# Attention: one table of 24 half steps orders all engines, and a batch's output is made in single-bank pieces over six groups

### Which function is being tuned?

```python
q = (x @ Wq.T + bq).reshape(B, S, H, 2 * hd).transpose(0, 2, 1, 3)
...
a1 = jax.nn.softmax(s1, axis=-1)
a2 = jax.nn.softmax(s2, axis=-1)
lam = LAMBDA_INIT + jnp.exp(jnp.sum(lq1 * lk1, -1)) - jnp.exp(jnp.sum(lq2 * lk2, -1))
attn = a1 - lam.astype(dtype)[None, :, None, None] * a2
out = jnp.einsum('bhqk,bhkd->bhqd', attn, v)
rms = jnp.mean(out * out, axis=-1, keepdims=True)
out = out * jax.lax.rsqrt(rms + EPS)
out = out * head_norm_w[None, :, None, :]
...
return out @ Wo.T + bo
```

### Which lines change?

One table, `STEPS`, now says for each half step what is done and in which order: m a maximum, s the scores and their exponentials, v half a block of products with the values, x a diagonal mask, r and R the rows on TensorE and ScalarE, L their split on GpSimd, h and H the transposes of heads and the copy out of them, d the denominators, A the sum of heads, o and O the two copies out of bank 7. All engines walk through it. Maxima, products and masks stand at other half steps than before, some half steps hold two maxima or two products, and others none; the units of the maximum come in another order. The number of each kind in a group stays as it was (19 m, 20 v, 8 x).

A batch's output no longer takes turns of the bank pairs. It is cut into four joins and four output pieces of one bank each, which take turns with the scores in banks 4, 5 and 6; they lie at half steps 12 and 18 of the groups w = 8b + 9 and 8b + 10 (joins) and at half step 12 of the four groups after these (output), with the sums, moments and normalisations beside them. The squares and means are also cut into pieces. For the last batch the old functions stay, in the next stage.

```diff
+    STEPS = (
+        "rRsmm", "svm", "svvmOx", "smLv", "sxhH", "s", "s", "smv", "smv", "smxv", "sxmvovm", "sv", "sdmm",
+        "sv", "smv", "smv", "sAmv", "smvmx", "svm", "svm", "svxxv", "s", "sx", "sv",
+    )
     last = lambda i, y: (i, y, 128 * (i // 4 * 4), 128 * (i % 4 + 1))
-    left = [[(i, y, 0, 512)] for i in range(4, 8) for y in HALF]
-    right = [[last(i, y)] for i in (3, 7) for y in HALF]
-    shorter = [[last(i, y)] for i in (2, 6) for y in HALF]
-    short = [[last(i, y) for y in HALF] for i in (1, 5)] + [[last(i, y) for y in HALF for i in (0, 4)]]
-    placed = dict(zip((5, 9, 13, 15, 16, 19, 21, 22), left)) | dict(zip((0, 2, 8, 10), right))
-    placed |= dict(zip((1, 6, 14, 18), shorter)) | dict(zip((11, 12, 3), short))
-    units = [placed[s] for s in sorted(placed)]
-    unit_of = {s: u for u, s in enumerate(sorted(placed))}
-    weighted = {5: (0, 0), 6: (0, 1), 7: (1, 0), 8: (1, 1), 9: (2, 0), 10: (3, 0)} | {13 + k: (4 + k // 2, k % 2) for k in range(10)}
-    weighted |= {23: (9, 0), 24: (9, 1), 25: (10, 0), 26: (11, 0)}
+    some = [[(i, y, 0, 512)] for i in range(4, 8) for y in HALF] + [[last(i, y)] for i in (3, 7, 2, 6) for y in HALF]
+    some += [[last(i, y) for y in HALF] for i in (1, 5)] + [[last(i, y) for y in HALF for i in (0, 4)]]
+    units = [some[k] for k in (15, 18, 12, 10, 1, 7, 6, 16, 0, 9, 8, 17, 2, 13, 3, 4, 5, 14, 11)]
+    halves = [(0, 0), (0, 1), (1, 0), (1, 1), (2, 0), (3, 0)] + [(4 + k // 2, k % 2) for k in range(12)] + [(10, 0), (11, 0)]
+    OVER = 3
+    diagonal = (0, 1, 2, 3, 8, 9, 10, 11)
...
+    joined = {(1, 12): 0, (1, 18): 1, (2, 12): 2, (2, 18): 3}
+    put_out = {(3, 12): 0, (4, 12): 1, (5, 12): 2, (6, 12): 3}
+    added = {(3, 13): 0, (4, 13): 1, (5, 13): 2, (6, 13): 3}
+    rooted = {(4, 15): 0, (6, 15): 1}
+    normed = {(4, 17): 0, (4, 19): 1, (6, 17): 2, (6, 19): 3}
+    squared = {(0, 16 + i): i for i in range(8)}
+    scaled = {(1, 2 + i): i for i in range(8)}
+    all_squared = (1, 1)
+    meant = {(0, 18): 0, (0, 20): 1, (0, 22): 2, (1, 0): 3}
...
+    def steps():
+
+        for w in range(-2, 32):
+            nth = dict.fromkeys("mvx", 0)
+            for s in range(24):
+                for c in STEPS[s]:
+                    k = nth.get(c, 0)
+                    nth[c] = k + 1
+                    yield w, s, c, k
+                if w > 7:
+                    yield w, s, "end", (w % 8, s)
+                elif w >= 0:
+                    yield w, s, "end", None
...
+    def single(key, sem, value):
+        bank = singles[len(single_turns) % 3]
+        single_turns[key] = (bank, single_freed.get(bank))
+        single_freed[bank] = (sem, value)
...
+    for w, s, c, k in steps():
+        b = w // 8 - 1
+        if c == "m" and w + 2 < 32:
+            turn(("max", w + 2, k), S.mx, NU * (w + 2) + k + 1)
+            if w < 0 and k == NU - 1:
+                turn(("rows", w + 2), S.mhi, w + 3)
+        if c == "r" and 1 <= w < 31:
+            turn(("rows", w + 1), S.mhi, w + 2)
+        if c == "h" and w >= 1:
+            turn(("heads", w - 1), S.ohs, w)
+        if c == "s" and w >= 0:
+            for i in scores_of(w, s):
+                single(("score", i), S.ex, i + 1)
+        if c == "end":
+            if k in joined:
+                single(("join", b, joined[k]), S.pj, 4 * b + joined[k] + 1)
+            if k in put_out:
+                single(("out", b, put_out[k]), S.op, 4 * b + put_out[k] + 1)
             if s in joins.get(w, ()):
                 turn(("matrix", joins[w][s]), M.clo, 2 * joins[w][s] + 2)
...
+        def join_part(b, j):
+            kb, _ = single_turns["join", b, j]
+            c = slice(512 * (j // 2), 512 * (j // 2) + 512)
+            e.wait_ge(S.pe_pj, 4 * b + j + 1)
+            e.wait_ge(S.ms, 4 * b + 4)
+            e.activation(OTT[:, j % 2, c], PS[:, kb, :], ACT.Copy).then_inc(S.pj, 1)
...
+        def add_out(b, q):
+            kb, _ = single_turns["out", b, q]
+            xs = X[:, 8 * b + 2 * q:8 * b + 2 * q + 2, :]
+            e.wait_ge(S.pe_op, 4 * b + q + 1)
+            e.wait_ge(S.bo, b + 1)
+            e.tensor_tensor(xs, xs, PS[:, kb, :].rearrange("p (i d) -> p i d", i=2), ALU.add).then_inc(S.op, 1)
+
+        def moments(b, q):
+            c, t0 = 2 * (q % 2), 8 * b + 2 * q
+            e.wait_ge(S.op, 4 * b + q + 1)
+            a = layernorm_stats(e, own.dve, K.ST[:, c:c + 2, :], K.MV[:, c:c + 2, :], [X[:, t0 + i, :] for i in HALF])
+            if q % 2:
+                a.then_inc(S.mv4, 1)
+
+        def norm_two(b, q):
+            e.wait_ge(S.rs4, 2 * b + q // 2 + 1)
+            for i in HALF:
+                x, c = X[:, 8 * b + 2 * q + i, :], 2 * (q % 2) + i
+                a = e.tensor_scalar(x, x, K.MV[:, c, 0:1], K.RS[:, c:c + 1], ALU.subtract, ALU.mult)
+            if q % 2:
+                a.then_inc(S.xd, 1)
...
+        def join_part(b, j):
+            kb, free = single_turns["join", b, j]
+            k, h = j % 2, j // 2
+            e.wait_ge(*free)
+            e.wait_ge(S.osc1, 8 * b + 4 * h + 4)
+            for i in QUAD:
+                a = e.transpose(PS[:, kb, 128 * i:128 * i + 128], OA[b % 2][:, 4 * h + i, 128 * k:128 * k + 128], K.IDN[:])
+            a.then_inc(S.pe_pj, 1)
+
+        def out_part(b, q):
+            kb, free = single_turns["out", b, q]
+            e.wait_ge(*free)
+            e.wait_ge(S.pj, 4 * b + 2 * (q // 2) + 2)
+            e.wait_ge(S.hnw, 2)
+            for i in HALF:
+                t = 2 * q + i
+                for k in HALF:
+                    a = e.matmul(PS[:, kb, 256 * i:256 * i + 256], OTT[:, k, 128 * t:128 * t + 128], WO1[:, k, :], start=k == 0, stop=k == 1)
+            a.then_inc(S.pe_op, 1)
...
+        def next_half(n):
+            j, half = halves[n % 20]
+            products(12 * (n // 20) + j, half)
+
+        for w, s, c, k in steps():
+            if c == "m" and w + 2 < 32:
+                maximum(w + 2, k)
+                if w < 0 and k == NU - 1:
+                    put_rows(w + 2)
+            if c == "s" and w >= 0:
+                scores(w, s)
+            if c == "v" and 20 * w + k >= OVER:
+                next_half(20 * w + k - OVER)
+            if c == "r" and 1 <= w < 31:
+                put_rows(w + 1)
+            if c == "h" and w >= 1:
+                pe_heads(e, w - 1)
+            if c == "end":
+                b = w // 8 - 1
                 if s in join_half.get(w, ()):
                     matrix(*join_half[w][s])
-                if tail(w) is not None:
-                    b = tail(w)
-                    if s == 9:
-                        pe_join(e, b)
-                    if s in (12, 17):
-                        pe_out(e, b, s // 17)
-            if w < 0:
-                put_rows(w + 2)
-        for s in (24, 25, 26):
-            products(372 + weighted[s][0], weighted[s][1])
+                if k in joined:
+                    join_part(b, joined[k])
+                if k in put_out:
+                    out_part(b, put_out[k])
+        for k in range(OVER):
+            next_half(640 - OVER + k)
```

More of the change, by code:

```diff
@@ L1750, in attention, with scores_of @@
     exps_to = lambda m: first_exp[12] * (m // 12) + first_exp[m % 12]
-    def tail(w):
-        return (w - 9) // 8 if w >= 9 and w % 8 == 1 else None
+    joined = {(1, 12): 0, (1, 18): 1, (2, 12): 2, (2, 18): 3}
[19 more added lines that the diff above has]
+                    yield w, s, "end", None
     turns = {}
     freed = {}
+    single_turns = {}
+    single_freed = {}
+    singles = (4, 5, 6)
     joins = {30: {s: (s - 7) // 5 for s in (7, 12, 17)}, 31: {12: 3}}
     join_half = {w: {s + i: (2 * y + i // 2, i % 2) for s, y in joins[w].items() for i in QUAD} for w in joins}
+    def scores_of(w, s):
+        j = s // 2
+        first = exps_to(12 * w + j)
+        if heads_two[j]:
+            return () if s % 2 else (first, first + 1)
+        return first + 2 * (s % 2), first + 2 * (s % 2) + 1
+    def single(key, sem, value):
+        bank = singles[len(single_turns) % 3]
+        single_turns[key] = (bank, single_freed.get(bank))
+        single_freed[bank] = (sem, value)
     def turn(key, sem, value, bank=None):
@@ L1907, in pool @@
         low_rows(1)
[L1908 to L1925, removed]
+        for w, s, c, k in steps():
+            if c == "L" and 1 <= w < 31:
+                low_rows(w + 1)
+            if c == "x" and w >= 0:
+                m = 12 * w + diagonal[k]
+                e.wait_ge(S.ex, exps_to(m + 1))
+                e.affine_select(out=E[:, m % NE, :, 0:128], in_=E[:, m % NE, :, 0:128], pattern=[[0, 4], [1, 128]],
+                                compare_op=ALU.is_ge, fill=0.0, base=0, channel_multiplier=-1).then_inc(S.sel, 1)
+            if c == "A" and w >= 1:
+                add_heads(w - 1)
+            if c == "end" and k in squared:
+                square(w // 8 - 1, squared[k])
+            if c == "end" and k in scaled:
+                scale(w // 8 - 1, scaled[k])
```

(111 more changed lines are left out.)

109 lines of the change are left out of this document (26 added, 83 removed).

### Where does the old version spend its time?

One profiled execution on the slowest core, in us unless ns is written; L12 is line 12 of the kernel. 1 busy time (PEld: TensorE's weight loads), 2 busy tenths in 40 slices (PEclk: granted clock), 3 DMA queues, 4 the chain that ended last, 5 costly groups with the idle time before them and its releaser, 6 DMA issues.

```text
span 2442.5 us, 50583 instructions
## 1 busy us (share of the span) xinstructions
PE 2217.5 (91%) x17816; PEld 1367.4 (56%) x17816; DVE 1581.1 (65%) x2653; ACT 1244.2 (51%) x2537; POOL 713.6 (29%) x797
## 2 busy tenths in 40 slices
PE   7999999889999999976866999899989998999998
PEld 5777777556666666655652333333333334347887
DVE  3556666643333333338999888788878887844878
ACT  6666665213433322323322778777767876774110
POOL 1222322102333333325553232422232342223000
PEclk9999999999999999988885999999999999999999
DMA  4223334651222222232431011010001100210000
GB/s 170 87 87 103 114 113 164 207 200 32 53 36 38 38 36 38 38 98 97 164 141 41 28 48 39 30 43 33 32 25 52 37 28 28 63 37 1 18 26 27
DMA packets 89900, 164.19 MB, mean 67 GB/s; under 512 B 15952, under 2 KB 64080, under 8 KB 88000
## 3 DMA queue, kind: packets, MB, share of 16 engines
q1 hardware_dynamic: 76032, 142.20, 16.9%
q0 software_dynamic: 13632, 18.77, 4.8%
HBM read 99.91 MB, written 60.49 MB: 66 GB/s over the span
## 4 chain that ended last, share of the span: by engine, by line
PE 54%; DVE 11%; ACT 6%; issue 5%; DMA 2%; SPq 0%; POOL 0%; ACTq 0%; DVEq 0%
PE PS L2169 10%; PE PS L1404 8%; PE PS L58 6%; PE PS L60 6%; PE PS L59 6%; PE PS L2232 6%; PE PS L2193 4%; ACT E L1983 4%; DVE NM L2079 3%; PE PS L2188 2%; PE PS L1389 2%; DVE X L2416 2%; DVE TT L1597 2%; PE PS L2123 1%; PE PS L2144 1%
## 5 line engine op out<-in xcount | busy, mean ns | idle before, releaser
L2079 DVE TENSOR_REDUCE NM<-PS 128x2 f32<-128x1024 f32 (+3 forms) x608 | 679.9, 1160 | 138.2 <-PE PS L2193 131.9
L1983 ACT ACTIVATE E<-PS 128x512 f32<-128x512 f32 (+2 forms) x1280 | 626.1, 560 | 206.7 <-PE PS L2232 194.9
L2169 PE MATMUL PS<-E,VP 128*32 128x256 f32 (+1 forms) x5120 | 370.8, 371 | 0.5 <-ACT OT L2010 0.5
L1916 POOL TENSOR_SCALAR_AFFINE_SELECT E<-E 128x512 f32<-128x512 f32 x256 | 162.5, 635 | 411.7 <-ACT E L1983 411.6
L1201 DVE SCALAR_TENSOR_TENSOR XIL<-PS,XSC,XIH 128x128 f16<-128x128 f32 x142 | 43.2, 346 | 335.4 <-ACT XIH L997 335.4
L2232 PE MATMUL PS<-QK 50*128 50x512 f16 (+3 forms) x1152 | 214.2, 329 | 16.2 <-ACT E L1983 16.0
L1032 ACT ACTIVATE HB<-PS 128x768 f32<-128x768 f32 x71 | 57.6, 811 | 300.8 <-PE PS L1389 300.8
L2169 PEld LDWEIGHTS PS<-E,VP 128*32 128x32 f32 x5120 | 108.4, 109 | 161.0 <-issue 117.3
L1404 PE MATMUL PS<-WALL,HB 128*128 x852 | 195.7, 379 | 1.0 <-ACT HB L1032 1.0
L2193 PE MATMUL PS<-QK 48*128 48x512 f16 (+3 forms) x1152 | 180.6, 344 | 9.6 <-DVE NM L2079 9.0
L941 POOL DMA_INDIRECT XB<-x_normed,IDX x71 | 71.1, 1001 | 364.9 <-DVE GAT L1217 315.5
(11 more groups left out here) (347 smaller groups left out, 4178.6 us busy)
## 6 DMA issues: line engine op xcount, KB each, us to landing
parts<-PP SPq DMA_DIRECT2D x32, 512.0 KB, 3.0
WIN<-in_we SPq DMA_DIRECT2D x16, 768.0 KB, 5.2
QK<-parts SPq DMA_DIRECT2D x96, 128.0 KB
WALL<-pairs_of_weights SPq DMA_DIRECT2D x7, 1536.0 KB
pairs_of_weights<-WPH SPq DMA_DIRECT2D x16, 384.0 KB, 2.3
pairs_of_weights<-WPL SPq DMA_DIRECT2D x16, 384.0 KB, 3.2
WALL<-in_we SPq DMA_DIRECT2D x8, 768.0 KB
QK<-parts SPq DMA_DIRECT2D x96, 64.0 KB
```

What stands on the lines that cost most here:

```text
L1916: e.affine_select(out=E[:, m % NE, :, 0:128], in_=E[:, m % NE, :, 0:128], pattern=[[0, 4], [1, 128]], compare_op=ALU.is_ge, fill=0.0, base ...
L1983: e.activation(dst, src, ACT.Exp, scale=unit).then_inc(S.ex, 1)
L2079: e.tensor_reduce(dst, src, AX, ALU.max).then_inc(S.mx, 1)
L2169: a = e.matmul(PS[32 * jj:32 * jj + 32, 7, 512 - n + c0:512 - n + c1], VP[b % 2][:, kt, 17 * hd:17 * hd + 32], E[:, m % NE, jj, c0:c1], st ...
```

### How fast was the old version?

| | |
|---|---|
| median of 3 runs | 2443.26 us (2440.05 to 2448.67) |
| profiled execution | 2444.31 us, span 2442.5 us |
| TensorE matmul, busy | 2217.5 us (91%) |
| VectorE, busy | 1581.1 us (65%) |
| ScalarE, busy | 1244.2 us (51%) |
| GpSimd, busy | 713.6 us (29%) |

### What happened to the run time?

The kernel now needs 3.6% less time.

The changed kernel takes 2359.34 us (median of 4 runs, 2356.93 to 2361.77) beside 2445.97 us for the kernel before on the same chip: a ratio of 0.9643, 95% interval 0.9621 to 0.9665. That is 13 us under the low end of the predicted range.

The account below looks back on a forecast made before the run. No single engine was taken as full; in-order waits between TensorE, bank pairs and exponentials bound the group. Gains of 42 and 4 us summed to 46, near 2398 us; forecast 2403 us, 8 in 10 between 2372 and 2440 us.

Parts of the forecast that it names:

- VectorE has 4.4 us of gaps a group, in-order waits make them: Groups between head transposes: 26.16 us long, VectorE busy 21.82 us, about 4.4 us going into in-order waits.
- A third of the gaps goes, 1.3 us a group, 42 us in all: Each group: an estimated third of the 4.4 us of gaps goes, to about 24.9 us, 42 us over 32 groups.
- The gain comes from moving the maxima away from the head transposes: Bank pairs at the head transposes: less often held by a copy ScalarE does late; part of the 1.3 us a group.
- The output goes from 13.4 to 12 us extra a batch, 4 us in all: Groups carrying a batch's output: output in pieces cuts the extra from 13.4 to about 12 us, 4 us over three batches.
- In-order waits tend to come back elsewhere: Whole kernel: waits returning elsewhere move the forecast from near 2398 us to 2403 us.
- Half steps without a maximum starve VectorE: Groups, with the borrowed score bank stalling exponentials: 1 us a group more, about 2475 us; chance of slower 0.14.

### Why was the prediction right in direction and too small in size?

**The main cause.** TensorE runs its queue in order and feeds two engines, ScalarE by scores and VectorE by maxima, and the change put that queue into an order that leaves both with less to wait for, with the same work. In a plain group before, ScalarE waited 4.8 us for scores and VectorE 4.3 us for maxima; after, 1.2 and 1.6 us, and the group went from 26.16 to 23.33 us. The new order with the old output took 2377.4 us, the output in pieces with the old order 2444.1 us, beside 2448.2 us before.

No single edit of the order carries this. In the new table, with all else kept, the maxima put ahead of the scores inside each half step gave 26.1 us a group (2428.9 us), the maxima put back at their old half steps, ahead of the scores, 26.8 us (at a granted clock of 1.00), the products and masks put back 25.8 us, the rows and head transposes put back 24.3 us. Scores first alone, in the old order, gave 25.18 us and 2419.9 us, 1.0 of the 2.8 us. How the parts work on one another stays open. One way is seen where two maxima stood together ahead of the scores in the new table: TensorE waited 0.57 us for a bank pair that VectorE still held, and ScalarE idled 0.83 us behind it. In the kernel before, TensorE's matmuls waited for VectorE only 0.2 us a group, so this way is little of what held it back.

**"VectorE has 4.4 us of gaps a group, in-order waits make them": right.** The gaps fell to 1.6 us. With VectorE's reductions cut by 2.1 us a group, the plain group of the old kernel stayed at 26.16 us: VectorE wasn't the limit there.

**"A third of the gaps goes, 1.3 us a group, 42 us in all": this step failed, it was sized too small.** Measured are 2.82 us a group, 85 us over 30 groups, nearly two thirds of the gaps. The third had no row behind it. The forecast looked at the gaps around the head transposes; of VectorE's gaps 2.5 us lay there and at the rows, and another 1.8 us near the end of the group, behind half steps without a maximum, and these are gone altogether. ScalarE's 4.8 us of waits for scores weren't counted, and with them the order inside a half step ("sm" in the new table, where the old loop had the maximum ahead of the scores).

**"The gain comes from moving the maxima away from the head transposes": a smaller part.** With rows and head transposes put back into the half steps 4 to 6, a group took 24.27 us, so their place is worth 0.9 us of the 2.8.

**"The output goes from 13.4 to 12 us extra a batch, 4 us in all": about right for the sum, but by luck, since its parts came out otherwise.** The 13.4 us left out the group w = 8, with 2.0 us extra. Over the groups w = 8 to 14 the extra time went from 15.4 to 12.6 us; the three batches gained 2.8 and 3.8 us and lost 1.5, 5 us in all, the loss in the group w = 30 (37.42 us, before 32.85, with the new order and the old output 31.84). With the new order and the old one-group output the first batch cost 21.9 us (about 2.7 of them, by an estimate, from a lower granted clock there): the pieces are worth 9.3 us in that batch in the new order, and nothing in the old one (15.3 us, the kernel at 0.998 of before).

**"In-order waits tend to come back elsewhere", taken as 5 us off: not in the plain groups.** All seven groups w = 1 to 7 were shorter by 2.8 us. The group w = 30 became 4.6 us longer, which is near the 5 us by chance. Waits did come back where one part of the order was moved without the others: rows and heads alone made the kernel 2458.0 us, products and masks alone 2461.5 us, beside 2449.0 us before.

**"Half steps without a maximum starve VectorE", the way to a slower kernel: hardly.** VectorE idles for 1.03 us at the start of a group, behind four half steps without a maximum, and 0.53 us at the head transposes, together 1.6. Removing VectorE work from the changed kernel gave 23.05 us a group, removing TensorE work 23.12, both 22.83. So neither engine alone is the limit of the new group, and a further order of the same work has, by an estimate from these runs, no more than about 0.3 us a group to win.

### What carries over to other kernels?

When one in-order engine feeds two others, count the waits of both consumers when a reorder is priced, and list where in a round each gap stands, since one queue makes them all. Work whose buffer doesn't depend on the slower consumer is worth trying ahead: here that was 1.0 us a group by itself, and without it the new order gained nothing in a plain group. A part of a reorder can't be priced alone: three parts that gave -0.6, +0.6 and +0.5 us a group singly (the first with scores first in it, which alone gave -1.0) gave -2.8 together. Before filling an idle gap, cut work of that engine and see whether the stretch shrinks; a gap of 1.03 us that was filled with work taken ahead made the group 0.45 us longer.

### What did the runs show beside this?

Less work on TensorE didn't make the old kernel faster, though its plain groups fell from 26.16 to 25.48 us (2444.2 us in all, ratio 0.9993, 0.9967 to 1.0019). Three of its plain groups (length, busy us, then the granted clock):

```profile
1431.26:1456.73 25.47, 24.08 (x266) 9.11 (x265) 21.42 (x22) 20.84 (x45) 7.85 (x15) 1.00 0.10 34
...
1482.22:1509.17 26.95, 25.56 (x267) 9.10 (x266) 21.60 (x22) 20.85 (x45) 7.85 (x15) 0.94 0.09 31
...
1707.69:1736.00 28.31, 26.92 (x267) 9.04 (x266) 21.70 (x22) 20.88 (x45) 7.86 (x15) 0.88 0.09 31
```

In some plain groups the granted clock was 0.94 or 0.88, that is 1.2 GHz in a part of the group and 2.4 GHz in the rest, and these took 1.5 and 2.8 us longer with VectorE and ScalarE busy for as long as ever. Why the clock fell in these groups was not tried.
